# Thirteen warm-up matmuls that wait for their own operand, in a cross-attention kernel on eight cores

**Profile.** The page is one execution under the profiler, slowest core; times in us unless marked ns, Lnnn a source line. Parts: engine busy times, 40 slices in busy tenths (PEclk is TensorE's granted clock), DMA queues, the critical chain, the costliest instruction groups (busy, mean ns, idle before and its releaser), DMA issues.

```text
span 293.3 us, 7263 instructions; the slowest of 8 cores (288.7 to 293.3 us)
## 1 busy us (share of the span) xinstructions
PE 274.3 (94%) x2842; PEld 242.4 (83%) x2842; DVE 185.6 (63%) x573; ACT 137.9 (47%) x311; POOL 61.1 (21%) x109
## 2 busy tenths in 40 slices
PE   5699999887989999999999999999999999799997
PEld 3499888776989989889989989898988987686875
DVE  2864587762348787855377878663598976028733
ACT  2464444961422477735322675852121377244750
POOL 0909342400085000000094000001480000060000
PEclk9899999999999999999999999999999999999999
DMA  6997876428574102814266103714681003650001
GB/s 168 295 289 152 196 123 176 134 60 217 127 189 140 34 20 52 221 48 119 66 135 155 24 6 85 204 54 108 144 207 33 4 4 75 145 119 4 4 2 41
DMA packets 22052, 32.10 MB, mean 109 GB/s; under 512 B 5596, under 2 KB 17338, under 8 KB 22011
## 3 DMA queue, kind: packets, MB, share of 16 engines
q1 hardware_dynamic: 17442, 22.66, 30.3%
q0 software_dynamic: 3552, 7.83, 12.1%
q10 hardware_dynamic: 1024, 1.15, 1.5%
HBM read 11.93 MB, written 0.57 MB: 43 GB/s over the span
## 4 chain that ended last, share of the span: by engine, by line
PE 76%; DVE 8%; ACT 6%; DMA 5%; issue 3%; SPq 1%; DVEq 0%
PE ring_banks L1016 43%; PE outputs_pair L1169 9%; PE ring_banks L1130 7%; PE ring_banks L1146 7%; PE ring_banks L1026 5%; ACT prob L609 4%; DVE row_max L802 3%; DMA q_st<-max_rows 3%; DMA ctx_in<-in_ctxT_dram 2%; PE outputs_pair L1130 2%; PE ring_banks L1277 2%; DVE prob L819 1%; DVE ctx_lo L765 1%; SPq L405 1%; PE ring_banks L1259 1%
## 5 line engine op out<-in xcount | busy, mean ns | idle before, releaser
L1016 PE MATMUL ring_banks<-w_hi,ctx_hi 128*125 128x320 f32 (+1 forms) x128 | 41.7, 326 | 2.7 <-issue 2.7
L1146 PE MATMUL ring_banks<-q_st,k_st 103*125 103x224 f32 x240 | 42.2, 289 | 1.7 <-DMA q_st<-max_rows 0.8
L1130 PE MATMUL ring_banks<-k_st,q_st 96*112 96x376 f32 (+1 forms) x130 | 38.1, 356 | 2.5 <-issue 1.8
L1016 PE MATMUL ring_banks<-w_lo,ctx_hi 128*125 128x320 f32 (+1 forms) x128 | 40.1, 313 | 0.0
L1016 PE MATMUL ring_banks<-w_hi,ctx_lo 128*125 128x320 f32 (+1 forms) x128 | 40.0, 313 | 0.0
L1146 PEld LDWEIGHTS ring_banks<-q_st,k_st 103*125 103x125 f32 x240 | 33.9, 188 | 6.9 <-issue 3.4
L819 DVE TENSOR_TENSOR prob<-ring_banks,semT 125x448 f32<-125x448 f32 x60 | 34.3, 619 | 8.3 <-PE ring_banks L1146 6.9
L609 ACT ACTIVATE prob<-prob 125x448 f32<-125x448 f32 x60 | 32.6, 579 | 10.7 <-DVE prob L819 10.5
L1169 PE MATMUL outputs_pair<-prob,val 125*17 125x112 f32 x1280 | 37.0, 260 | 0.5 <-ACT prob L609 0.3
L807 DVE CUSTOM_DVE_ANT_0 ring_banks<-ring_banks,sem_f 112x298 f32<-112x298 f32 x80 | 37.3, 466 | 0.0
L615 ACT ACTIVATE prob<-ring_banks 125x448 f32<-125x448 f32 x60 | 29.3, 547 | 9.6 <-PE ring_banks L1146 9.1
(11 more groups left out here) (145 smaller groups left out, 487.5 us busy)
## 6 DMA issues: line engine op xcount, KB each, us to landing
ctx_in<-in_ctxT_dram SPq DMA_DIRECT2D x4, 752.0 KB, 5.7
k_st<-k_hi POOLq DMA_DIRECT2D x16, 141.0 KB, 3.1
k_st<-k_hi SPq DMA_DIRECT2D x16, 141.0 KB, 2.6
q_st<-q_hi SPq DMA_DIRECT2D x24, 84.0 KB, 2.2
k_st<-k_hi POOLq DMA_DIRECT2D x16, 94.0 KB, 3.2
k_st<-k_hi SPq DMA_DIRECT2D x16, 94.0 KB, 2.6
q_st<-q_hi SPq DMA_DIRECT2D x24, 56.0 KB, 2.0
wq<-in_Wq_dram SPq DMA_DIRECT2D x2, 576.0 KB, 8.1
```

The source lines that it names most:

```text
L1016: last = nc.tensor.matmul(dst, *terms[t], start=(t == 0), stop=(t == n - 1))
L1130: last = nc.tensor.matmul(t[0:S, 0:TP], q_st[place][0:rows, p, r * S:r * S + S], k_st[place][0:rows, p, :], start=True, stop=True)
L1146: last = nc.tensor.matmul(t[0:CT, r * PAIR_W:r * PAIR_W + PAIR_W], k_st[place][0:K_EXP, p, c * CT:c * CT + CT], q_st[place][0:K_EXP, p, :] ...
```

**Starting point.**

- time, median of 3 runs: 296.7 us (295.69 to 297.92)
- the profiled execution: 295.13 us, span 293.3 us on its slowest core
- spans of the 8 cores: 288.7 to 293.3 us
- PE busy: 274.3 us, 94% of the span
- VectorE, ScalarE, GpSimd busy: 63%, 47%, 21%
- PE's share of the chain that ended last: 76%
- granted clock, cores 0, 3, 4, 6: 1.000
- granted clock, cores 2 and 7; 1 and 5: 0.994; 0.988

**Computes.**

```python
def L0(x, ctx, side, Wq, Wk, Wv, Wk_ip, Wv_ip, Wout, bout):
    text, ip = ctx[:, :77], ctx[:, 77:]
    q, k, v = x @ Wq, text @ Wk, text @ Wv
    text_out = softmax(heads(q) @ heads(k).T * scale) @ heads(v)
    text_probs = softmax(q @ k.T * scale)
    sem = (text_probs @ text) @ ip.T * scale
    ip_probs = softmax(heads(q) @ heads(ip @ Wk_ip).T * scale + 0.5 * sem) * side
    return (text_out + ip_probs @ heads(ip @ Wv_ip)) @ Wout + bout + x

def L1(x, ctx, boxes, wq, wk, wv, wk_ip, wv_ip, wout, bout):
    text, ip = ctx[:, :-8], ctx[:, -8:]
    out = softmax(heads(x @ wq) @ heads(text @ wk).T / 4) @ heads(text @ wv)
    out_ip = softmax(heads(x @ wq) @ heads(ip @ wk_ip).T / 4 + mask(boxes)) @ heads(ip @ wv_ip)
    return (out + out_ip) @ wout + bout + x
```

**Patch.** The warm-up matmuls wait for the zeroed columns of their own bank instead of all zeroed columns and tiles; that wait now stands behind them. There are thirteen of them instead of five.

```diff
-        WARM = 5
+        WARM = 13
...
                 if kind == "warm":

                     pe.wait_ge(rows_zeroed, 1)
-                    pe.wait_ge(zeroed, ZEROED)
+                    pe.wait_ge(ring_free[SLOTS - 1], 1)
                     for n in range(WARM):
                         nc.tensor.matmul(ps[SLOTS - 1][0:S, 0:KC * S], rowT[:, 0, :], rowT[:, :, :], start=True, stop=True)
+                    pe.wait_ge(zeroed, ZEROED)
```

**Effect.** The kernel now needs 0.79% more time.

The changed kernel takes 299.94 us (median of 17 runs, 296.67 to 322.69), against 296.9 us for the kernel before in the same comparison. The ratio is 1.0079, with a 95% interval from 1.0053 to 1.0105: slower by 0.8%, where 295.8 us and a range of 294.4 to 297.1 us had been predicted. The profiled execution of the changed kernel took 302.15 us, more than its median, so it is read here core by core for mechanisms, and sizes are taken from the comparisons.

What follows compares the result with a forecast made beforehand. The slowest core was taken to set the time; the four slow cores were given 1 us for keeping the clock at 2.4 GHz, entered as 296.7 - 0.9 = 295.8 us, range 294.4 to 297.1.

Steps and rivals of the forecast that it cites:

- The warm-up's start, its end and the clock: Before the first product: warm-up starts near 1.5 us, ends at 11.0, at most near 12; clock stays 2.4 GHz on all cores.
- I give them 1 us: Gain granted to the four slow cores (1, 2, 5, 7), though little of their slow stretch was said to reach the end.
- the slow stretch: First products at the half clock, 1.2 GHz, until 15.8 us on core 2; priced at some 24 products x 0.12 us = 2.7 us.
- The change acts only before the first real product: Claim that the change acts only before PE's first product, at 12.01 us on core 2, where PE has nothing to do.
- The strongest way to a slower time: Clock rises late on a core with early data, thirteen matmuls end after 12 us, 1 us delay reaches the end: 297.6 us.

**Why the prediction was wrong.**

**The main cause.** The prediction was 295.8 us, 1 us faster, and the changed kernel took 299.94 us and is 0.8% slower. It is slower because it makes PE's program 33 instructions longer, not because of when or how long the warm-up runs. PE's instructions arrive during the run in blocks of 16 KB over the same DMA engines as the data. With the longer program one block starts about 2.4 us sooner, at 76 us, 0.9 to 1.2 us after the issue of a query stack that PE soon needs. The stack lands after 3.2 to 3.7 us instead of 2.2, the next two issues on SyncE's queue take 1.7 to 2.3 us instead of 1.2, and PE idles 1.65 us instead of 0.68 (mean of the cores) before the first maximum of layer 1. After the longer idle the clock falls to 1.2 GHz on some cores, for 3.4 to 6.8 us. That the length of the program costs is shown by a pair of kernels with the same warm-up of 4096 columns from 1.46 us: as eight matmuls of 512 columns (13 instructions more than the original) it takes 1.0010 of the original's time, as sixteen of 256 (45 more) 1.0087. The change, at 33 more, takes 1.0079. The original with nothing but 33 instructions of waits added takes 1.0046 (1.0001 to 1.0090); its warm-up also began 1.5 us later, so that run alone would not decide. That the cost falls at this block is read from the profiles: of all eight cores of each of the three kernels with 33 or 45 more instructions the stack lands late (2.6 to 3.7 us), of none in the three kernels with 0 to 13 more (2.1 to 2.2 us).

**How it adds up.** Taken at the mean start of the same VectorE instructions over the cores, the changed kernel is 0.1 us behind the original at 78 us, 1.1 us behind at the first maximum of layer 1, and 2.1 us behind at 90 us, after the clock has fallen on some cores. These 2.1 us stand against 0.8% of 297 us, or 2.3 us. In the pair it is less clean. The kernel with sixteen narrow matmuls is level with the other at 64.5 us, 0.9 us behind at 78 us, 1.5 us at the first maximum and 1.8 us at 90 us. So only half of its lag arises at the block. The first 0.9 us arise near 70 us, where PE waits up to 2.1 us for the load of layer 0's output weights. Since the slowest core sets the time, a clock that falls on a few cores should weigh more there than in the mean; that is argued, not measured.

**The warm-up's start, its end and the clock: right.** It was forecast to start near 1.5 us, to end near 11.0 us and at most near 12, and to keep the clock at 2.4 GHz from the first product, with the clock rising near 6 us. It starts at 1.46 us, the clock rises between 5.2 and 6.8 us on the five cores whose records show it, the warm-up ends between 10.9 and 11.7 us, and no core has a half-clock stretch before 80 us.

**The gain of 1 us from it: wrong.** This is the term "I give them 1 us", the benefit granted to the four cores that began at the half clock (0.9 us in the final sum). In the original the products of the slow stretch ran 0.27 us apart instead of 0.15, but a core at the full clock gained nothing by being ahead: its chain of waits went over the load of the next weight, until 19.8 us on core 0, and its next run of products began at 21.41 us, against 21.14 us on core 2 with its slow stretch. The prediction had seen that, and still kept 1 us. It also priced the slow stretch at 24 products x 0.12 us = 2.7 us. The product is 2.9 us, and on core 2, whose stretch holds 13 products, it is 1.6 us; about 24 fit the 6.8 us of cores 1 and 5. A warm-up of eight matmuls of 512 columns from 1.46 us keeps the clock at the start and leaves the stack's landing as it was. Over the executions that the ratio compares, 20% of the cores lost any clock, against 76% for the original, and yet the mean span of a core is 292.1 us against 292.0, and the ratio 1.0010 (0.9979 to 1.0041). The reverse holds too: five matmuls started early let all eight cores run at half clock for 3.4 to 6.8 us within the first 19 us, and the ratio is 1.0017 (0.9970 to 1.0063). In this kernel the clock in the first 19 us is worth nothing that could be measured, where the two intervals end at 0.4% and 0.6%.

**What was missing: any term after the first 20 us.** The sentence "The change acts only before the first real product" is the step that failed. It put everything behind the first product at nothing, but the longer program still acts at 76 us, where the held-up stack and the clock after it cost 2 of the 2.1 us above. The strongest way to a slower time was seen in a delay of the first product by late warm-up matmuls (297.6 us). That delay happens, on core 4 by 1.2 us (11.25 instead of 10.02 us in the two profiled executions), but that core waits for a split weight until 13.15 us in the original anyway. With the eight matmuls of 512 columns the same core's first product is 0.7 us late (10.71 us), without a loss that could be measured.

**A block of instructions as a cost.** The Trainium skill, in "Runtime: NRT & Kernel Launch", section "Instruction fetch mechanics", says that the instruction memories are refilled in blocks of 16 KiB or 256 instructions, by a DMA queue of the sequencer's own, and that the cost of crossing a block is "mostly hidden". The trace agrees on the size (packets of 16,384 bytes on queue 8) and not on the second for this place: here a stack of data lands 1.0 to 1.6 us late while a block is under way, PE resumes 0.1 us after the data it waits for have landed, and the kernel is 0.8% slower.

**Still open.** Why SyncE's next two issues take longer while the block is under way is not shown; only that they did on 23 of the 24 cores of the three kernels with the late landing (1.6 to 2.5 us), and on none of the 24 cores of the other three (1.2 us). Nor is it shown whether the blocks that moved elsewhere add to the loss, and whether one of them lengthens the wait near 70 us for layer 0's output weights: its longest cases (2.1 to 3.1 us) are all in kernels with 33 or 45 more instructions, but its mean over the cores does not follow the length. In the profiled execution of the changed kernel the cores end 3.6 us behind the original in the mean, so 1.5 us come after 92 us. It has a half-clock stretch at 122 us and one at 279 us on core 2, for which no run here was made.

**What to carry to other kernels.**

An instruction added to a long program is also a shift of everything behind it: if the program arrives in blocks over the data's DMA engines, look at where the instruction queue's packets fall before and after, and which transfer is under way there. When a warm-up is lengthened, wider matmuls add less to the program than more matmuls; here the same columns in 8 matmuls instead of 16 differed by 0.8% of the whole kernel. That depends on where the blocks happen to fall, and was seen for this kernel only. And before paying for a faster clock in a stretch, check what ends it: a stretch that ends at a weight's landing gives back nothing.

**What the runs showed of the hardware that had not been expected.**

- A single instruction packet of 16 KB (1.1 to 1.4 us of one of 16 DMA engines) delays an 84 KB transfer issued about 1 us before it by 1.0 to 1.6 us, on each of the eight cores of the changed kernel. Started 2.0 us or more after that issue, it does not delay it.
- Waits that are already met are not free: 33 instructions of them on PE's queue, from 1.26 us on, moved the start of the warm-up from 3.40 to 4.93 us, some 0.1 us each.
- An idle stretch of PE of 1.6 to 2.0 us in the middle of dense work was followed by a fall to 1.2 GHz on three of the seven cores that had it in the changed kernel (0, 1 and 6), and not on the others (2, 3, 4 and 7). The Trainium skill, in "TensorE: Matmul & The Clock Gate", section "HAM oscillation — how this bites in real kernels", describes how the clock falls in a matmul kernel that waits on DMA between its tiles. The trace agrees in kind: after the wait for the stack the clock fell at 84.1 to 87.1 us on those three cores.
